# Four regroupings in one kernel: the key sums, the value-output tiles, the down-weight quads and the first turned pair

## What was changed

- The sums of key tiles are issued three tiles behind the products and not two, with a third buffer for the weighted rows.
- J tiles have four buffers, and their stores are issued by ScalarE, in turns with its sums of the down weight, and no longer by SyncE.
- Each down quad is scaled by GpSimd in unit 28, 30, ... 58, kept by ScalarE one unit later, ahead of the last silu of that unit, and made into slots by VectorE two units later, in two pieces: t13 ahead of the join of the block 22, t2 and t4 behind it.
- In units 14 to 27 the product of block 22 with its gate is done by VectorE, not by GpSimd. Two late pieces of the down weight's sum go into one unit, twice.
- The seven down slots are loaded by ScalarE. The first turned pair (hqT of pair 0) is loaded one tile in unit 61 and one in unit 62.
- J for the last stage is loaded in one DMA a half; its second half is loaded in down pair 5, not in pair 1. Some buffers of the last stage lie elsewhere.

```diff
+DQ_SCALE = [2 * NS + 2 * n for n in range(16)]
+DQ_KEEP = [u + 1 for u in DQ_SCALE]
+DQ_COMB = [u + 2 for u in DQ_SCALE]
...
-    w2 = ring("w2", 2, D, BF16, 188.0)
+    w2 = ring("w2", 2, D, BF16, 188.0) + ring("w2b", 1, D, BF16, 18.0)
...
-    J16 = ring("J16", 2, D, BF16, 184.0)
+    J16 = ring("J16", 4, D, BF16, 184.0)
... SyncE
-            for j in range(16):
-                store_j(j)
-                if j == 8:
-                    load_xiT(sp, 0)
-                    load_quad(19)
+            load_xiT(sp, 0)
+            load_quad(19)
...
-                if c == 1 and 7 <= p:
-                    n = 2 * (p - 7)
-                    if n < 16:
-                        load_dquad(n)
-                    if n:
-                        store_dquad(n - 1)
-                if c == 3 and 7 <= p < 15:
-                    n = 2 * (p - 7)
-                    load_dquad(n + 1)
+                if u == DQ_SCALE[0] - 1:
+                    load_dquad(0)
+                if u in DQ_COMB:
+                    n = DQ_COMB.index(u)
+                    if n + 1 < 16:
+                        load_dquad(n + 1)
                     store_dquad(n)
                 if u == 61:
-                    load_hT(sp, 0)
-                    sp.wait_ge(do_stored.h, 256)
-                    load_wd(0, 0)
+                    load_hT(sp, 0, (0,))
                 if u == 62:
-                    sp.wait_ge(p3.h, 2 * 61 + 2)
-                    load_wd(1, 1)
-                    load_wd(2, 4)
-                    load_wd(2, 3)
-                    load_wd(2, 5)
+                    load_hT(sp, 0, (1,))
... ScalarE
+            def store_j(j):
+                a.wait_ge(j_added.h, j + 1)
+                j_stored[j % 4].up(a.dma_start(out=J_d[j // 8, j % 8], in_=J16[j % 4]), 16)
+
             for j in range(DS_J):
                 dsum_piece(j)
                 if j + 3 < DS_J:
                     dsum_load(j + 3)
+                for m in range(16):
+                    if m * DS_J // 16 == j:
+                        store_j(m)
...
+            def load_wd(i, q):
+                wd_loaded[i].up(a.dma_start(out=WD[q].bitcast(F16), in_=wd_d[q].bitcast(F16)), 16)
...
-                if c == 1 and 8 <= p:
-                    dquad_keep(2 * (p - 8) + 1)
-                if c == 3 and 7 <= p < 15:
-                    dquad_keep(2 * (p - 7))
                 snap(2, sn3, u, 0, p7, ad22)
                 snap(2, sn3, u, 1, p7, ad22)
+                if u == 62:
+                    a.wait_ge(p3.h, 2 * 61 + 2)
+                    load_wd(1, 1)
+                    load_wd(2, 4)
+                    load_wd(2, 3)
+                    load_wd(2, 5)
+                    load_wd(3, 6)
...
+                if u in DQ_KEEP:
+                    dquad_keep(DQ_KEEP.index(u))
                 silu(si12, ad12, u, G12, 2 * p)
...
+                if u == 61:
+                    a.wait_ge(p3.h, 2 * 60 + 2)
+                    a.wait_ge(do_stored.h, 256)
+                    load_wd(0, 0)
... VectorE, a unit
+                if u in DQ_COMB:
+                    dquad_t13(DQ_COMB.index(u))
                 joined(u, ad22, 6, p5, sn3, 2, G22, m22, hpart(u, 1, 1))
...
-                if c == 1 and 8 <= p:
-                    dquad_t(2 * (p - 8) + 1)
-                if c == 3 and 7 <= p < 15:
-                    dquad_t(2 * (p - 7))
+                if u in DQ_COMB:
+                    dquad_t24(DQ_COMB.index(u))
...
                 m21.up(v.tensor_tensor(hpart(u, 1, 0), Pb[2 + u % 2], G21, ALU.mult))
+                if NS <= u < 2 * NS:
+                    v.wait_ge(si22.h, u + 1)
+                    v.wait_ge(ad22.h, 2 * u + 2)
+                    m22.up(v.tensor_tensor(hpart(u, 1, 1), hpart(u, 1, 1), G22, ALU.mult))
... GpSimd
-                gated(u, m22, si22, ad22, G22, 1, 1)
+                if not NS <= u < 2 * NS:
+                    gated(u, m22, si22, ad22, G22, 1, 1)
...
-                if c == 2 and 7 <= p < 15:
-                    dquad(2 * (p - 7))
-                if c == 0 and 8 <= p:
-                    dquad(2 * (p - 8) + 1)
+                if u in DQ_SCALE:
+                    dquad(DQ_SCALE.index(u))
... TensorE
-                if i >= NT + 2:
-                    sums(i - 2)
+                if i >= NT + 3:
+                    sums(i - 3)
```

More of the change, by code:

```diff
@@ L62 @@
 DS_J = 20
+DS_UNIT = {j: NS + 2 + (j - DS_J) // 2 if j < DS_J + 4 else NS + j - DS_J for j in range(DS_J, 32)}
+DQ_SCALE = [2 * NS + 2 * n for n in range(16)]
+DQ_KEEP = [u + 1 for u in DQ_SCALE]
+DQ_COMB = [u + 2 for u in DQ_SCALE]
 GSUM = {r: 3 if r % 2 else 2 for r in range(-1, 12)}
@@ L112, in build_nc @@
     wbc = sb("wbc", [128, 128], F32, 16.5)
-    wsum = ring("wsum", 2, 32, F32, 17.0) + ring("wsum2", 1, 32, F32, 18.0)
+    wsum = ring("wsum", 2, 32, F32, 17.0) + ring("wsum2", 1, 32, F32, 16.5)
     xinvv = sb("xinvv", [128, NT], F32, 17.25)
@@ L154, in build_nc @@
     junk = sb("junk", [128, D], BF16, 18.0)
-    wpart = ring("wpart", 3, 4, BF16, 18.25)
-    wrest = ring("wrest", 3, 4, F32, 18.3125)
+    wpart = ring("wpart", 3, 4, BF16, 16.75)
+    wrest = ring("wrest", 3, 4, F32, 16.875)
     gkd = [sb("gkd0", [128, D], F32, 128.0), sb("gkd1", [128, D], F32, 180.0)]
@@ L201, in build_nc @@
     WD = [sb("WD%d" % q, [128, 16 * 512], FP8, o)
-          for q, o in enumerate((36.0, 44.0, 116.0, 60.0, 52.0, 68.0, 108.0))]
+          for q, o in enumerate((36.0, 44.0, 116.0, 60.0, 52.0, 68.0, 212.0))]
     hqT = [sb("hqT0", [128, 2 * I], F16, 20.0), sb("hqT1", [128, 2 * I], F16, 164.0)]
-    Sd = [ring("Sd0", 4, 2048, F16, 76.0), ring("Sd1", 4, 2048, F16, 148.0)]
-    J = [ring("J0", 8, D, BF16, 92.0), ring("J1", 8, D, BF16, 132.0)]
+    Sd = [ring("Sd0", 4, 2048, F16, 76.0), ring("Sd1", 4, 2048, F16, 132.0)]
+    Jb = [sb("J0", [128, 8 * D], BF16, 92.0), sb("J1", [128, 8 * D], BF16, 148.0)]
+    J = [[Jb[b][:, k * D:(k + 1) * D] for k in range(8)] for b in range(2)]
     xnT = ring("xnT", 4, D, BF16, 124.0)
@@ L208, in build_nc @@
     xd = ring("xd", 3, D, F32, 186.0)
-    ybuf = ring("ybuf", 3, D, F32, 212.0) + ring("ybuf3", 1, D, F32, 200.0)
+    ybuf = ring("ybuf", 2, D, F32, 108.0) + ring("ybuf2", 1, D, F32, 220.0) + ring("ybuf3", 1, D, F32, 200.0)
     P = [nc.alloc_psum_tensor("P%d" % i, [128, D], F32).ap() for i in range(4)]
@@ L217, in pq, with w2s, w2_prev @@
         return P[i % 2 if i < NT else i % 3]
+    def w2s(i):
+        return i % 2 if i < NT else i % 3
+    def w2_prev(i):
+        return max([m for m in range(i) if w2s(m) == w2s(i)], default=-1)
     def rows(t):
@@ L286, in build_nc @@
         j_added = sig("j_added")
-        j_stored = sigs("j_stored", 2)
+        j_stored = sigs("j_stored", 4)
         cg_done = sig("cg_done")
@@ L306, in build_nc @@
         hT_loaded = sigs("hT_loaded", 2)
-        J_loaded = sigs("J_loaded", 2)
+        J_loaded = sig("J_loaded")
         xd_loaded = sigs("xd_loaded", 3)
@@ L497, in sync_prog, with load_hT @@
                 sp.wait_ge(y_stored[i].h, 16 * (NT // 4))
+            for i in range(4):
+                sp.wait_ge(j_stored[i].h, 64)
             for i in range(2):
-                sp.wait_ge(j_stored[i].h, 128)
                 sp.wait_ge(hq_stored[i].h, 64 * NP)
                 sp.wait_ge(xi_stored[i].h, 16 * NTB)
-        def load_hT(sp, p):
+        def load_hT(sp, p, tiles=(0, 1)):
             if p == 0:
@@ L508, in load_hT @@
             if p == 1:
+                sp.wait_ge(p3.h, 128)
                 sp.wait_ge(hq_done.h, 8 * (NP - 1))
@@ L514, in load_hT @@
                     sp.wait_ge(hq_stored[i].h, 16 * 4 * NP)
-            for tile in range(2):
+            for tile in tiles:
                 t = 2 * p + tile
@@ L749, in scalar_prog @@
             a.wait_ge(cg_done.h, 2)
+            a.wait_ge(j_stored[2].h, 64)
+            a.wait_ge(j_stored[3].h, 64)
             a.wait_ge(qp3.h, 16)
@@ L776, in scalar_prog @@
                     snap(0, sn1, u + 1, 1, p1, ad11)
-                j = DS_J + u - NS - 2
-                if DS_J <= j < 32:
+                for j in [j for j in range(DS_J, 32) if DS_UNIT[j] == u][:1]:
                     dsum_piece(j)
@@ L785, in scalar_prog @@
                 si21.up(a.activation(G21, Pb[u % 2], AF.Silu, scale=cgv[:, 2 * p + 1:2 * p + 2]))
+                if u in DQ_KEEP:
+                    dquad_keep(DQ_KEEP.index(u))
                 silu(si12, ad12, u, G12, 2 * p)
+                for j in [j for j in range(DS_J, 32) if DS_UNIT[j] == u][1:]:
+                    dsum_piece(j)
+                    if j + 2 < 32:
+                        dsum_load(j + 2)
+                if u == 61:
+                    a.wait_ge(p3.h, 2 * 60 + 2)
+                    a.wait_ge(do_stored.h, 256)
+                    load_wd(0, 0)
             def load_xT(t):
@@ L807, in load_J @@
                     a.wait_ge(hq_done.h, 8 * NP)
-                for k in range(8):
-                    J_loaded[b].up(a.dma_start(out=J[b][k], in_=J_d[b, k]), 16)
```

(73 more changed lines are left out.)

12 lines of the change are left out of this document (1 added, 11 removed).

## What the kernel has to compute

```python
# x: (16, 2048, 1024); one normalized input feeds both branches
xn = layernorm(x)
# attention
query, key_, value = xn @ Wq, xn @ Wk, xn @ Wv
alpha = softmax(query / 32, axis=-1)
global_query = sum(query * alpha, axis=1)
p = global_query[:, None, :] * key_
beta = softmax(p / 32, axis=-1)
global_key = sum(p * beta, axis=1)
attn = query + (global_key[:, None, :] * value) @ Wr
# feed forward: weights rounded to -1, 0, 1 over their mean magnitude,
# activations to 8 bits over their row's largest value
g = bitlinear(xn, w_gate)          # 1024 -> 4096
u = bitlinear(xn, w_up)
ffn = bitlinear(silu(g) * u, w_down)   # 4096 -> 1024
out = x + attn + ffn
```

## Baseline

| what | value |
|---|---|
| three runs | 1986.72, 1989.84, 2006.05 us |
| the profiled execution | 1987.62 us |
| span of the slowest core in it | 1986.1 us (8 cores: 1972.3 to 1986.1) |
| PE (TensorE) busy | 1683.9 us, 85% |
| DVE (VectorE) busy | 1235.8 us, 62% |
| ACT (ScalarE) busy | 762.4 us, 38% |
| POOL (GpSimd) busy | 926.5 us, 47% |

### Its profile

The page is one execution under the profiler, slowest core; times in us unless marked ns, Lnnn a source line. Parts: engine busy times, 40 slices in busy tenths (PEclk is TensorE's granted clock), DMA queues, the critical chain, the costliest instruction groups (busy, mean ns, idle before and its releaser), DMA issues.

```text
span 1986.1 us, 27078 instructions; the slowest of 8 cores (1972.3 to 1986.1 us)
## 1 busy us (share of the span) xinstructions
PE 1683.9 (85%) x7555; PEld 739.1 (37%) x7555; DVE 1235.8 (62%) x1489; ACT 762.4 (38%) x1220; POOL 926.5 (47%) x693
## 2 busy tenths in 40 slices
PE   3567777788698999778899999999777999999998
PEld 1223333233243333333344444444333444444443
DVE  4567869687288996465677778778433343433433
ACT  5576656544254545345444544454300000000000
POOL 4446776131076664678778877878531000000000
PEclk9888899898899999899999999999988999999999
DMA  8877789757746654777433333333596657576661
GB/s 266 256 232 227 217 269 280 250 186 256 168 119 168 164 155 131 171 179 199 138 108 91 105 115 115 109 109 104 146 271 174 157 143 157 140 147 162 145 158 55
DMA packets 297474, 334.70 MB, mean 169 GB/s; under 512 B 190448, under 2 KB 237552, under 8 KB 286704
## 3 DMA queue, kind: packets, MB, share of 16 engines
q1 hardware_dynamic: 263056, 221.81, 41.0%
q10 hardware_dynamic: 34272, 111.16, 19.1%
HBM read 193.99 MB, written 93.32 MB: 145 GB/s over the span
## 4 chain that ended last, share of the span: by engine, by line
PE 41%; DVE 17%; DMA 14%; issue 12%; SPq 6%; ACT 5%; POOL 3%; DVEq 1%; ACTq 1%; POOLq 0%
PE P L1401 20%; PE P L1466 14%; SPq L518 5%; DMA hq_d<-hq 4%; DMA hqT<-hq_d 3%; PE P L1474 3%; PE P L1369 2%; DVE Wall L942 2%; DVE Wall L945 2%; DMA J_d<-J 2%; DVE small L889 2%; DMA sst<-wu 2%; DMA xiT<-xi_d 2%; DVE G L1051 1%; POOL hq L1275 1%
## 5 line engine op out<-in xcount | busy, mean ns | idle before, releaser
L1401 PE MATMUL P<-Wall,Sg 128*128 128x512 fp8e4 x2048 | 475.0, 384 | 41.7 <-DVE G L1051 38.3
L1401 PE MATMUL P<-Wall,xiT 128*128 128x512 fp8e4 x1536 | 366.4, 386 | 63.1 <-ACT U L732 52.7
L1258 POOL TENSOR_TENSOR hbuf<-hbuf,G 128x512 f32<-128x512 f32 x192 | 255.2, 1333 | 253.2 <-ACT G L736 251.5
L1401 PEld LDWEIGHTS P<-Wall,Sg 128*128 128x128 f16 x2048 | 199.5, 99 | 300.7 <-issue 76.6
L736 ACT ACTIVATE G<-G,late 128x512 f32<-128x512 f32 x192 | 140.0, 729 | 327.1 <-DVE G L1051 325.0
L732 ACT COPY U<-P 128x512 f32<-128x512 f32 x384 | 211.9, 587 | 131.4 <-PE P L1401 115.5
L1401 PEld LDWEIGHTS P<-Wall,xiT 128*128 128x128 f16 x1536 | 149.7, 99 | 258.0 <-issue 88.7
L1466 PE MATMUL P<-WD,Sd 128*128 128x512 fp8e4 x1024 | 235.2, 383 | 8.2 <-ACT V L815 4.9
L815 ACT COPY V<-P 128x512 f32<-128x512 f32 x48 | 28.2, 587 | 495.1 <-PE P L1466 488.5
L1051 DVE TENSOR_TENSOR G<-P,U 128x512 f32<-128x512 f32 x192 | 131.2, 684 | 96.2 <-POOL hq L1275 48.6
L1466 PE MATMUL P<-WD,hqT 128*128 128x512 fp8e4 x768 | 173.3, 383 | 14.9 <-DMA hqT<-hq_d 14.0
(11 more groups left out here) (112 smaller groups left out, 2020.2 us busy)
## 6 DMA issues: line engine op xcount, KB each, us to landing
hq_d<-hq SPq DMA_DIRECT2D x128, 256.0 KB, 3.6
xbuf<-x SPq DMA_DIRECT2D x32, 512.0 KB, 7.2
sst<-wg ACTq DMA_DIRECT2D x32, 512.0 KB, 6.5
sst<-wu ACTq DMA_DIRECT2D x32, 512.0 KB, 8.7
qst<-wg SPq DMA_DIRECT2D x16, 1024.0 KB, 9.3
qst<-wu SPq DMA_DIRECT2D x16, 1024.0 KB, 9.2
dst<-wd SPq DMA_DIRECT2D x16, 1024.0 KB, 5.2
xd<-x ACTq DMA_DIRECT2D x32, 512.0 KB, 5.0
```

Source lines behind the costliest of these rows:

```text
L1258: m.up(g.tensor_tensor(h, h, gt, ALU.mult))
L1401: last = te.matmul(ps, lhs[kb], wslot(w, c, kb, s), start=(fresh and kb == 0), stop=(kb == 3), skip_group_check=True)
```

## Forecast, written ahead of the run

TensorE was taken to bound most of the kernel, waiting in the changed stretches for engines that work in order. Gains of 25, 9, 8, 9 and 3 us sum to 54, from 1989.8 to about 1936 us, range 1915 to 1965.

## On the chip

Faster: a run takes 1.4% less time than it did.

The changed kernel took 1966.43 us (median of four runs, 1954.49 to 1975.15) against 1990.97 us before (four runs). The ratio is 0.9862, with a 95% interval of 0.9816 to 0.9908: 24.5 us faster, 1.4 us above the range, and less than half of the 54 us that the prediction summed up.

What follows compares the result with a forecast made beforehand.

Steps and rivals of the forecast that it cites:

- the quads: Down-weight quads, units 28 to 59: new timing takes back 1.6 us of about 2.1 lost at each of 16, 25 us.
- the product moved off GpSimd in units 14 to 27: Units 14 to 27: one product per unit moved to VectorE gains 1.3 us for each of seven pairs, 9 us.
- the J tiles: J tiles: four buffers cover most of TensorE's 11.81 us wait for a buffer whose store is late, 8 us.
- behind loads that arrive late: J tiles: ScalarE now issues the stores after late-arriving loads; no separate size given.
- the handover to the down products: Start of the down products: splitting the first turned pair and moving slot loads off SyncE returns 9 us.
- Key sums: Key tiles: VectorE is the fuller engine, so another tile of distance gives about 3 us.

## Looking back

### Why the prediction was right in sign and wrong in size

**The main cause.** The kernel is faster because ScalarE and VectorE no longer hold TensorE up at each of the 16 down-weight quads (a quad is a sixteenth of the down weight, made into seven fp8 slots between the products). Units 28 to 59 went from 425.6 to 405.7 us on the median core of the profiled execution. The new timing of the quads put alone into the kernel before gave 1961.5 and 1967.1 us, ratio 0.9822, as much as the whole change (0.9862, and 0.9886 in seven later runs); the whole change without it gave 0.9944. The parts do not add up: alone the quads are worth 35 us and all the rest 8, together 25. How much of the quads' gain is ScalarE's and how much VectorE's was not run apart.

**Right in kind, and a little too large: the quads** (25 us summed). The prediction read 2.1 us lost per quad, from 53.05 us for four units against 48.9 of products, and took 1.6 us back. Measured: (53.05 - 50.55) / 2 = 1.25 us per quad, 20 us for 16; units 60 to 62 add 3 us. The wait that it named, ScalarE standing still for GpSimd's scaling, was there at eight of the 16 quads (27.3 us on core 3); at the others it was the keeping itself, 1.6 us ahead of the copies of PSUM. TensorE's waits for these copies went from 16 and 27.0 us to 8 and 13.4 us. Those that remain come once in a pair of rows, where the sums of the turned inputs stand in the chain (1.54 and 2.13 us); the prediction had not set them apart from the quads.

**Wrong: the product moved off GpSimd in units 14 to 27** (9 us summed). The step took busy time of GpSimd for time of the chain. The stretch went from 209.7 to 211.5 us, and with the product back on GpSimd it took 210.1 against 210.9. GpSimd was busy 147 us there in place of 161, and its waits for the stores of rounded tiles rose from 14.5 to 20.4 us.

**Wrong: the J tiles** (8 us summed). That four buffers would cover the late store was right; that ScalarE would come to the stores in time was not. It stood 8.82 and 11.77 us at pieces of the down weight ahead of them, and the stretch took 77.0 us in place of 75.8. With the stores issued by SyncE and the four buffers kept it took 70.8: 8 us under the 79.2 of the changed kernel on the same chip, and 5 under the kernel before. The prediction named the risk ("behind loads that arrive late") and did not price it. The Trainium skill (Perfetto Trace Analysis, Tensor Engine Instruction) says that ScalarE, VectorE and GpSimd work their queues strictly in order. The trace agrees: the J stores of ScalarE came only behind those two waits.

**Wrong: the handover to the down products** (9 us summed). TensorE's wait of 10.57 us in the last units did go, but mostly with the earlier quads: their new timing alone brought unit 63 to down pair 0 from 33.6 to 22.5 us, while the new handover with the old timing of the quads left it at 32.1. The step that the prediction credited, splitting the first turned pair (the first two tiles of rounded hidden values that are read back turned) and loading the seven slots of the down weight from ScalarE, made a race between two issuers. In five profiled executions with this handover and the new quads, 22 of the 28 cores on which the load of the first slot (slot 0, 1 MB) came behind the start of the second turned tile waited 4.4 to 34.9 us for the turned pair, and one of the 12 on which it came ahead (6.5 us). With slot 0 loaded by SyncE 0.6 us ahead of the turn, no core of eight waited, and they took 16.2 to 16.8 us from unit 63 to pair 0. With SyncE loading the pair and all slots in the old order, the kernel took 1954.6 and 1954.1 us, on a chip where the kernel before took 1999.2. The Trainium skill (DMA: Bandwidth & Descriptors, Queues, rings and completion order) says that the queues of SyncE and ScalarE have their rings on the same 16 DMA engines, which go round between them. The trace agrees as far as it goes: the loads, moved to ScalarE's queue, were not out of the turn's way, and one turn beside them took 25.13 us to issue.

**Missed: a gain that was not in the sum.** Down pair 1 to 2 fell from 45.5 to 32.1 us, because 2 MB of J are no longer loaded beside a turned pair: put back into pair 1, they made it 41.2. Some cores pay for it in pair 5: from down pair 5 to 6 the kernel before took 31.1 to 33.0 us, the changed kernel up to 41.5, and with J back in pair 1 32.5 at most.

**Key sums** (3 us summed): the stretch went from 183.9 to 183.1 us. TensorE's sums waited 31.5 us for the weighted rows before and not at all after, but its products waited 31.0 us for VectorE and for loaded tiles in place of 4.5 (slowest cores). The wait moved from one to the other. This was not run by itself.

**The sum over the cores.** The prediction added gains as if one core had them all, and the time is the slowest of eight. The gap from the median core to the slowest grew from 10 and 11 us on two chips before to 23 (median of four runs) and 17 (of seven) after, which is 6 to 13 us of the 30 that are missing. The rest is missing on the median core too: it gained 42 us in the profiled execution, some 10 of them by the loads of J that were not in the sum, and 32 us (1982.4 to 1950.7) over 18 runs before and seven after on another chip. That the time still was 1962.1 to 1990.7 us with slot 0 ahead of the turn, on a kernel without the stall, goes with two spreads in its profile: 204.9 to 225.2 us in units 14 to 27, and 31.1 to 42.6 us in down pair 5. No run took both away, so what the slowest core could gain stays open.

### What to carry to other kernels

When work of several engines is put between products, keep each piece a unit away from what it needs, so that an engine that works in order never stands at it; that alone was 1.8% here. A store or load handed to another issuer inherits everything ahead of it in that engine's list, and moves into other DMA traffic. On eight cores, read the spread of a stretch over the cores before summing its gain, since a race that goes well on three cores and badly on five is a loss, and a load moved out of the way of one transfer may meet the next.

### What the runs showed of the hardware

- Of the two 1 MB tiles of the first turned pair, the first was issued as a transposing DMA in 5.2 to 9.4 us in all profiled executions, the second in up to 30.4 us with 5 MB of plain loads issued by another engine behind its start. SyncE is held for that time, and its next two stores were slow to issue as well: behind the turn of 25.13 us they took 7.84 and 2.82 us, where two stores ahead of it took 0.55 and 0.53.
- With five of the other slots loaded only when the pair had landed, slot 0's load 0.7 us behind the start of the turn went with an issue of 11.0 to 15.2 us, and ahead of it with 7.4 to 7.7 us. In the run with the J tiles stored by SyncE slot 0 came 1.07 us behind on six cores, with five more slots behind that, and the turn was issued in 6.9 to 11.5 us; five of the six still waited for it. A short issue is no sign of an early landing.
- Slot 0 issued 4.3 to 7.0 us and five more slots 0.4 to 3.3 us ahead of the turn, in the run with the old timing of the quads, gave 18.5 to 25.9 us on all eight cores.
- The Trainium skill (Advanced Engine Details and Errata, X-Bar Transpose) says that transposing DMAs are as fast as plain ones on trn2. Here turned tiles of 1 MB took 10.6 us from issue to landing in the median of the changed kernel, and plain loads of 1 MB 5.1 us (down weight), 7.6 and 11.0 us (gate and up weights) and 22.6 us (the seven slots), each in its own traffic; no run compared the two alone.
